# Plain float32 products for the last stage's aggregation in a graph attention kernel

**Profile.** One profiled execution on the slowest core, in us unless ns is written; L12 is line 12 of the kernel. 1 busy time (PEld: TensorE's weight loads), 2 busy tenths in 40 slices (PEclk: granted clock), 3 DMA queues, 4 the chain that ended last, 5 costly groups with the idle time before them and its releaser, 6 DMA issues.

```text
span 1617.1 us, 35418 instructions
## 1 busy us (share of the span) xinstructions
PE 1576.5 (97%) x10809; PEld 1464.7 (91%) x10809; DVE 1349.3 (83%) x4009; ACT 1241.2 (77%) x2412; POOL 883.6 (55%) x726
## 2 busy tenths in 40 slices
PE   6999999999999999999999999999999999999995
PEld 6899999999998999999999989999999999999995
DVE  5799999999888787878787887888888886888884
ACT  3688888888877777777777777777777776699995
POOL 1355555656553554545454545666666666476553
PEclk7899999999999999999999999999999999999997
DMA  5320101110101000000000020010100101122221
GB/s 196 123 73 32 65 32 65 32 65 6 47 7 36 11 6 13 6 13 6 13 6 13 33 72 20 20 39 19 35 24 22 37 20 53 40 79 78 78 65 52
DMA packets 55059, 66.97 MB, mean 41 GB/s; under 512 B 2656, under 2 KB 47200, under 8 KB 54880
## 3 DMA queue, kind: packets, MB, share of 16 engines
q1 hardware_dynamic: 55008, 66.35, 12.7%
HBM read 53.76 MB, written 12.58 MB: 41 GB/s over the span
## 4 chain that ended last, share of the span: by engine, by line
PE 92%; DVE 4%; ACT 1%; issue 1%; DMA 1%; POOL 0%; POOLq 0%; SPq 0%; DVEq 0%; ACTq 0%
PE y_ps L888 12%; PE y_ps L890 12%; PE y_ps L889 12%; PE z_ps L888 11%; PE z_ps L889 11%; PE z_ps L890 11%; PE s_ps L890 4%; PE s_ps L888 4%; PE s_ps L889 4%; PE z_ps L932 3%; PE s_ps L911 3%; PE s_ps L900 1%; PE y_ps L968 1%; PE z_ps L911 1%; DVE w_lo L1316 0%
## 5 line engine op out<-in xcount | busy, mean ns | idle before, releaser
L888 PE MATMUL y_ps<-w_hi,gt_hi 128*128 128x256 f32 x1536 | 439.1, 286 | 9.1 <-DVE w_lo L1316 9.1
L889 PE MATMUL y_ps<-w_lo,gt_hi 128*128 128x256 f32 x1536 | 434.9, 283 | 0.0
L890 PE MATMUL y_ps<-w_hi,gt_lo 128*128 128x256 f32 x1536 | 434.9, 283 | 0.0
L727 ACT ACTIVATE z_ps<-z_ps,b_col 128x512 f32<-128x512 f32 x384 | 254.2, 662 | 147.2 <-PE z_ps L890 132.7
L1286 DVE TENSOR_TENSOR gt_lo<-z_ps,gt_hi 128x512 fp32r<-128x512 f32 x384 | 262.4, 684 | 55.8 <-ACT gt_hi L730 54.5
L888 PEld LDWEIGHTS y_ps<-w_hi,gt_hi 128*128 128x128 f32 x1536 | 294.9, 192 | 12.1 <-DVE w_lo L1316 10.4
L888 PE MATMUL z_ps<-ht_hi,w_hi 128*128 128x512 f32 x768 | 305.2, 397 | 0.4 <-DVE ht_lo L1280 0.3
L889 PE MATMUL z_ps<-ht_lo,w_hi 128*128 128x512 f32 x768 | 300.9, 392 | 0.0
L890 PE MATMUL z_ps<-ht_hi,w_lo 128*128 128x512 f32 x768 | 299.7, 390 | 0.0
L513 POOL TENSOR_TENSOR h_bias<-h,vec 128x1024 f32 (+1 forms) x48 | 115.3, 2403 | 332.1 <-DVE neg_max L1243 277.2
L889 PEld LDWEIGHTS y_ps<-w_lo,gt_hi 128*128 128x128 f32 x1536 | 295.0, 192 | 1.8
(11 more groups left out here) (157 smaller groups left out, 3711.0 us busy)
## 6 DMA issues: line engine op xcount, KB each, us to landing
h_bias<-in_adj SPq DMA_DIRECT2D x18, 512.0 KB, 4.3
state<-in_x SPq DMA_DIRECT2D x16, 512.0 KB, 3.6
mask<-mask_store SPq DMA_DIRECT2D x32, 256.0 KB, 2.7
w_raw<-in_x SPq DMA_DIRECT2D x16, 512.0 KB, 3.5
out_x<-state SPq DMA_DIRECT2D x16, 512.0 KB, 3.2
w_raw<-in_adj SPq DMA_DIRECT2D x13, 512.0 KB, 4.5
w_raw<-in_w SPq DMA_DIRECT2D x12, 512.0 KB, 4.4
mask_store<-mask SPq DMA_DIRECT2D x16, 256.0 KB, 4.3
```

The costliest lines, as they stand in the source:

```text
L727: nc.scalar.activation(z_ps[:, f % RING, :], z_ps[:, f % RING, :], ACT.Gelu, bias=b1_col[:, bass.ds(l * FB + f, 1)]).then_inc(g_done, 1)
L888: nc.tensor.matmul(out_ap, l_hi, r_hi, start=(first and n == 0), stop=False)
L889: nc.tensor.matmul(out_ap, l_hi, r_lo, start=False, stop=False)
L890: ins = nc.tensor.matmul(out_ap, l_lo, r_hi, start=False, stop=(last and n == len(pairs) - 1))
```

**Timings so far.**

| what | value |
| --- | --- |
| median of 3 runs | 1619.77 us (1616.52 to 1622.24) |
| profiled execution, its own time | 1618.96 us |
| span in its trace | 1617.1 us |
| mean granted TensorE clock | 0.982 |
| busy: PE, DVE, ACT, POOL | 97%, 83%, 77%, 55% of the span |
| chain that ended last, by engine | PE 92%, DVE 4%, ACT 1%, issue 1%, DMA 1% |

**Task.**

```python
h = jnp.maximum(_layernorm(x), 0.0)
Wh = jnp.einsum('bnf,fo->bno', h, W)
e = (Wh @ a1)[:, :, None] + (Wh @ a2)[:, None, :]
e = jnp.where(e > 0, e, 0.2 * e)
e = jnp.where(adj > 0, e, -9e15)
attention = jax.nn.softmax(e, axis=2)
kth = jax.lax.top_k(attention, 16)[0][:, :, -1:]
attention = jnp.where(attention < kth, 0.0, attention)
h_prime = jnp.einsum('bij,bjo->bio', attention, Wh)
x = x + jax.nn.elu(h_prime)
```

**Modification.** In the last stage the transposed probabilities and the projected rows are copied by ScalarE to plain float32 tensors in the memory of `pt_hi` and `gt_hi`. VectorE's passes over both (`transposed_low` and `project_low`, two instructions each a unit) are left out there. TensorE's aggregation, 24 float32r products a unit, becomes 8 plain float32 products of the same shapes, and it waits for ScalarE's copies. The projection waits for ScalarE's copy of the unit before in place of VectorE's.

```diff
+        def sb_two(rounded, plain, shape):
+            with nc.sbuf_tensor(rounded, shape, F32R) as first:
+                pass
+            return first, sb(plain, shape, F32)
...
-        pt_hi = sb("pt_hi", [P, GRAPHS, NB, N], F32R)
+        pt_hi, final_pt = sb_two("pt_hi", "final_pt", [P, GRAPHS, NB, N])
...
-        gt_hi = sb("gt_hi", [P, FB, TOK], F32R)
+        gt_hi, gt_f32 = sb_two("gt_hi", "gt_f32", [P, FB, TOK])
...
+        wh = [gt_f32[:, 2 * i:2 * i + 2, :].rearrange("p f (c d) -> p (f c) d", d=D)
+              for i in range(2)]
...
-                    nc.scalar.activation(wh_hi[p][:, 2 * b:2 * b + 2, :],
+                    nc.scalar.activation(wh[p][:, 2 * b:2 * b + 2, :],
...
-                transposed_hi(UNITS + k, pt_ps)
+                transposed_hi(UNITS + k, pt_ps, final_pt)
...
-                    pe.wait_ge(x_split, UNITS + d)
+                    pe.wait_ge(wh_hi_done, 2 * d)
...
+            def final_aggregate(u, p):
+                pe.wait_ge(pt_hi_done, GRAPHS * (u + 1))
+                pe.wait_ge(wh_hi_done, 2 * (u - UNITS + 1))
+                for b in range(GRAPHS):
+                    for i in range(NB):
+                        for j in range(NB):
+                            ins = nc.tensor.matmul(agg_ps[:, b * NB + i, :],
+                                                   final_pt[:, b, j, i * P:(i + 1) * P],
+                                                   wh[p][:, b * NB + j, :],
+                                                   start=(j == 0), stop=(j == NB - 1))
+                ins.then_inc(agg_done, 1)
...
-                aggregate(UNITS + k, agg_ps, wh_hi[p], wh_lo[p])
+                final_aggregate(UNITS + k, p)
...
-            project_low(0, 0)
...
-                transposed_low(u, pt_ps)
...
-                    project_low(k + 1, 1 - p)
```

More of the change, by code:

```diff
@@ L697, in exps, with transposed_hi @@
                 ins.then_inc(exp_done, 1)
-            def transposed_hi(u, of=st_ps):
+            def transposed_hi(u, of=st_ps, to=pt_hi):
                 if not (isinstance(u, int) and u == 0):
@@ L703, in transposed_hi @@
                 for b in range(GRAPHS):
-                    nc.scalar.activation(pt_hi[:, b, :, :].rearrange("p j i -> p (j i)"),
+                    nc.scalar.activation(to[:, b, :, :].rearrange("p j i -> p (j i)"),
                                          of[:, b, :], ACT.Copy).then_inc(pt_hi_done, 1)
@@ L1466, in _ @@
             begin(UNITS - 1, gathers=False)
[L1469 to L1475, removed]
             def final_logits(d, p):
```

**Predicted.** TensorE was taken to bound the last stage; fourteen units at +0.72 us (+10.1 us), ends nearly cancelling and perhaps half a microsecond back at the start, gave +9.6 us: 1629.4 us, range 1624.5 to 1636.5 (8 in 10).

**Outcome.** New time over old: 1.0039, so close to no change.

| what | before | after |
| --- | --- | --- |
| median of 15 runs | 1622.10 us | 1627.90 us |
| lowest to highest | 1616.52 to 1623.62 us | 1624.78 to 1630.36 us |
| ratio after to before, 95% interval | | 1.0039 (1.0030 to 1.0048) |
| span in the trace | 1617.1 us | 1624.4 us |

What follows compares the result with a forecast made beforehand.

Steps and rivals of the forecast that it cites:

- TensorE bounds the stage, VectorE does not: Steady unit, last stage: TensorE busy for all of 13.41 us, VectorE 11.61; removed VectorE passes lie off the path except at kernel's end.
- The price of a plain product: Aggregation, last stage: a plain float32 product of 256 columns takes 0.45 us, 3.6 us a unit, 0.72 more than before.
- four partial products: Inside one plain product on TensorE: all products of two halves are made, so four times 0.12 gives 0.48 us.
- the lower bound: Plain product's lower figure: 256 more columns of a rounded product cost 0.11 us; four times that gives 0.44 us.
- The ends of the stage: Last stage: kernel's end gives 0.9 us back, slower last two aggregations take about the same; start may give half a microsecond.
- the slower last two aggregations: Kernel's end: with plain products they take again about the 0.9 us gained by not waiting for VectorE.
- The sum: Whole kernel: fourteen units add 10.1 us, the ends and start adjust it to +9.6 us, so 1629.4 us.
- The other side: Aggregation: plain products at the transposes' rate, 0.26 us each, 0.8 us less a unit, near 1608 us; faster by over 0.3%: 0.06.
- the break-even: Aggregation: 8 plain products equal the 24 rounded ones' 2.88 us at 0.36 us for each plain product.

**Why the prediction was right, and which of its terms were off.**

The main cause of the outcome is that TensorE bounds the last stage and that 8 plain float32 products take longer on it than the 24 rounded ones they replace: 3.46 us against 2.88 us a unit at full clock. From the first projection of the stage to the end of the kernel the change cost 8.4 us: 8.1 us in fourteen units and 1.5 us for the last two aggregations, less 1.2 us that the removed VectorE work gave back at the two ends. In between that work was off the path that sets the end.

- **TensorE bounds the stage, VectorE does not.** Right. The whole change took VectorE from 11.61 to 8.72 us of a unit, and the unit still grew from 13.41 to 13.99 us. With the VectorE passes alone left out the unit stayed at 13.40 us and the stage, from its first projection to the end of the kernel, went from 228.50 to 227.27 us. With the plain products alone the unit was 13.98 us and the stage 237.23 us; with both it was 236.88 us.
- **The price of a plain product.** The forecast took 0.45 us, between 0.44 and 0.48, by counting four partial products; measured were 0.43 us (3.46 us for 8). The mechanism holds and the size was a little too high. What counts is the difference from the rounded products, and there 4% of a product's price becomes a quarter: 0.72 us a unit was forecast and 0.58 us came, so 14 units gave 8.1 us, not 10.1. The step that failed is the lower bound. It took the slope between a 256-column and a 512-column rounded product (0.12 and 0.23 us) and multiplied it by four; these figures come from starts given to 0.01 us, and four times that rounding is larger than the miss. With all plain products cut to 128 columns, 16 of them took 3.57 us or 0.223 us each, against 0.432 us for 256 columns: the price follows the columns nearly in proportion. The Trainium skill, page "FP8 and Floating Point Precision", section "TensorE Precision Notes", names four passes through the array for true float32. The trace agrees, since 0.432 us for four times 256 columns is 0.42 ns for each, the pace of a 2.4 GHz clock.
- **Whether it is the passes or the weight loads.** The forecast left this unsaid. The same cut doubled the weight loads and added 0.11 us a unit, not 3.5 us, so the loads hide behind the passes.
- **The ends of the stage.** The forecast was that at the end 0.9 us comes back, as the last aggregation need not wait for VectorE, that the slower last two aggregations take about the same again, and that the start gives back half a microsecond. With the VectorE passes alone left out, the start gave 0.4 us and the end 0.8 us, near the forecast. The two slower aggregations were mis-sized: at the forecast's own price they cost 1.4 us, not 0.9 us, and they cost 1.5 us, the end of the stage taking 28.54 us with plain products against 27.05 us with rounded ones, both without the passes. The last but one paid its 0.58 us, as ScalarE waits for its result before it copies the last probabilities. The last one paid 0.9 us, for it ran largely at the low clock with either kind of product: 5.5 us for the rounded ones at a mean granted clock of 0.52, and 6.4 us for the plain ones at 0.58. In all, the end took 0.7 us more than before (27.86 to 28.54 us) instead of nothing.
- **The sum.** The forecast was +9.6 us on a median of 1619.77 us, thus 1629.4 us; measured were 1627.9 us. Part of this closeness is luck. The measured growth is 6.3 us by the ratio 1.0039 (1.0030 to 1.0048), a third less than forecast, and the median of three runs that it was added to lay 2.3 us under the later median of 15 runs, 1622.10 us. In the traces the stage grew by 8.4 us and the code ahead of it took 1.1 us less, though it is the same. There the traces of five kernels differ by steps of 1.5 us at three places, where TensorE goes on after some 3 us of idle time: a stretch of work takes 5.85 us at full clock or 7.35 us at a mean granted clock of 0.77. It was slow at one of the three places in the trace before and at none in the trace after. Whether the medians, 5.8 us apart, differ from the stage's 8.4 us for the same reason stays open, as only one execution of each kernel was traced.
- **The other side.** The forecast named plain products at the pace of the transposes, 0.26 us each and about 1608 us. They took 0.43 us, over the break-even of 0.36 us, and the kernel was slower. The 0.26 us was itself a wrong reading: it took the 1.04 us that the record of eight transposes shows, but the next work starts 0.87 us after them, at 1452.30 after 1451.43, which makes 0.22 us for 256 columns. That next work, in the kernel before:

```profile
1452.30 1.04 PE L932 MATMUL z_ps<-ident,h 128*128 128x128 f32 x8
```

**What to carry to other kernels.**

In a stage where TensorE sets the period, three rounded products cost 0.36 us for 256 columns and one plain float32 product 0.43 us. The plain one is 20% dearer, so splitting by hand pays as long as other engines have time for the rests. Work taken from an engine with slack is worth only what it held up: here 40 us of VectorE's time were worth 1.2 us, at the ends of the stage, and 0.35 us once the products were plain. By the same argument plain products could pay where VectorE, not TensorE, bounds the unit; no run here has such a stage. Which engine bounds it is read from one window of a steady unit.

**What the runs showed of the hardware.**

- A plain float32 matmul of 128x128 weights and 256 columns appears as two records and takes 0.43 us at full clock; with 128 columns it takes 0.22 us. Its weight loads add nothing that is seen at 256 columns; 8 products more of half the width add 0.11 us in all.
- The last aggregation runs partly at about half clock after short idle times of TensorE, and how much of it does differs from kernel to kernel. The mean granted clock in it was 0.66 before and 0.52 with the VectorE passes alone left out, where the rounded products took 4.5 and 5.5 us. It was 0.58 after the change and 0.65 with the VectorE passes put back, where the plain products took 6.4 and 5.7 us. In the kernel before, the transposes ahead of it were slow already (1.82 us for eight, against 1.06 us after the change), and the last ten of its 24 products ran at full clock again. So an aggregation that starts sooner can last longer.
- The same code after the same idle time of TensorE, 2.9 to 3.2 us, went on at full clock in some traces and at the low clock in others: of 15 such places in five traces, 7 took 7.35 us and 8 took 5.85 us for the same work.
